# A graph attention layer on one core: attention times v in pairs of graphs, h transposed first in every step, and other first and last stages

### What does this kernel compute?

```python
h = jnp.maximum(_layernorm(x, axis=-1), 0.0)
q = (h @ Wq.T).reshape(B, N, 12, 32)
k = (h @ Wk.T).reshape(B, N, 12, 32)
v = (h @ Wv.T + bv).reshape(B, N, 12, 32)
a = jnp.einsum('bnhd,bmhd->bhnm', q, k) * SCALE + adj[:, None, :, :]
pad_mask = jnp.all(a == 0, axis=-1)
a = jnp.where(pad_mask[..., None], -jnp.inf, a)
a = jnp.nan_to_num(jax.nn.softmax(a, axis=-1))
o = jnp.einsum('bhnm,bmhd->bnhd', a, v).reshape(B, N, 384)
return x + o @ Wo.T + bo
```

### Which lines change?

On TensorE the transposes of h come first in a step. The attention of two graphs, s-5 and s-4, is multiplied with v in odd steps, in two banks, ahead of the scores; even steps have none. The output projection lags five graphs instead of four. ScalarE and VectorE take their parts of h ahead of those of o, and VectorE's rest of h comes ahead of the bias. In the beginning the weights of q and k are rounded a third at a time, those of q are loaded ahead of the third x, and the first projections are issued before a regular step. At the end the last three graphs, not two, are transposed by TensorE, and a written-out order (`finish`) replaces the last steps on TensorE, ScalarE and VectorE.

```diff
-USES = ["av", "h_t", "qk0", "o", "qk1", "qk2", "v"]
-AHEAD = {"av": -4, "h_t": 4, "o": -4, "v": 2}
-BY_PE = 2
+EVEN_USES = ["h_t", "qk0", "o", "qk1", "qk2", "v"]
+ODD_USES = ["h_t", "av0", "av1", "qk0", "o", "qk1", "qk2", "v"]
+USES = [(0, name) for name in EVEN_USES] + [(1, name) for name in ODD_USES]
+AHEAD = {"av0": -5, "av1": -4, "h_t": 4, "o": -5, "v": 2}
+BY_PE = 3
 LAST_TILES = (0, 2, 1)
...
+TURN, SCORE = "turn", "score"
+TILE_BANKS = {3: ((TURN, 2), (TURN, 0), (TURN, 0)), 2: ((SCORE, 0), (SCORE, 1), (SCORE, 2)),
+              1: ((SCORE, 0), (SCORE, 1), (SCORE, 2))}
+AV_BANKS = {6: (TURN, 3), 5: (TURN, 1), 4: (SCORE, 3), 3: (TURN, 3), 2: (TURN, 1)}
+LAST_AV_BANKS = ((TURN, 3), (TURN, 2), (SCORE, 0))
+O_BANKS = {7: (TURN, 0), 6: (TURN, 2), 5: (TURN, 1), 4: (TURN, 2), 3: (TURN, 0), 2: (SCORE, 3), 1: (TURN, 0)}
...
             def step(s):
                 if there(s + 3):
                     load_adj(s + 3)
-                if there(s - 4):
-                    store(s - 4)
+                if there(s - 5):
+                    store(s - 5)
                 if there(s + 10):
                     load_x(s + 10)
                 if there(s - 1):
                     put_aside(s - 1)
...
             load_x(0)
             load_x(1)
+            load_weights("q", wq_t)
             load_x(2)
-            load_weights("q", wq_t)
             load_weights("k", wk_t)
...
-            for s in range(-6, graphs):
+            for graph in range(4):
+                scale_of_h(graph)
+                root_of_h(graph)
+                make_h(graph)
+            scale_of_h(4)
+            root_of_h(4)
+            for s in range(-1, graphs - 2):
                 step(s)
+            normalise(graphs - 3)
+            add_bo(graphs - 4)
+            bias_v(graphs - 1)
+            add_bo(graphs - 3)
+            normalise(graphs - 2)
...
+            def attend_to(graph, ps):
                 pe.wait_ge(s_v_out, graph + 1)
                 for t in range(tiles):
                     last = attend_tile(graph, ps, t)
                 last.then_inc(s_av, 1)
+            def attend(s, name):
+                graph = s + AHEAD[name]
+                ps = bank(s, name)
+                pe.wait_ge(s_moved[graph % 2], landed(graph, 2))
+                attend_to(graph, ps)
...
+            def finish():
+                g = graphs
+                make_scores(g - 2)
+                product_out(g - 7, o_bank(g - 7))
+                pe.wait_ge(s_out, g - 7)
+                pe.wait_ge(s_attn, tiles * (g - 3) + 1)
+                turn_tile(g - 3, 0, 0)
+                make_scores(g - 1)
+                pe.wait_ge(s_moved[(g - 6) % 2], landed(g - 6, 2))
+                attend_to(g - 6, av_bank(g - 6))
+                pe.wait_ge(s_v_raw, g)
+                pe.wait_ge(s_moved[(g - 5) % 2], landed(g - 5, 2))
+                attend_to(g - 5, av_bank(g - 5))
+                pe.wait_ge(s_out, g - 6)
+                pe.wait_ge(s_attn, tiles * (g - 3) + 2)
+                turn_tile(g - 3, 1, 1)
+                pe.wait_ge(s_last_act, 1)
+                product_out(g - 6, o_bank(g - 6))
+                pe.wait_ge(s_last_act, 2)
+                pe.wait_ge(s_attn, tiles * (g - 3) + 3)
+                turn_tile(g - 3, 2, 2)
+                product_out(g - 5, o_bank(g - 5))
+                pe.wait_ge(s_biased, quads * g)
+                pe.wait_ge(s_fetched_last, DMA)
+                attend_to(g - 4, av_bank(g - 4))
                 for t in range(tiles):
+                    pe.wait_ge(s_attn, tiles * (g - 2) + t + 1)
+                    turn_tile(g - 2, t, t)
+                pe.wait_ge(s_last_act, 3)
+                attend_to(g - 3, av_bank(g - 3))
+                pe.wait_ge(s_out, g - 5)
+                product_out(g - 4, o_bank(g - 4))
+                product_out(g - 3, o_bank(g - 3))
+                pe.wait_ge(s_last_act, 5)
+                pe.wait_ge(s_last_dve, 1)
+                pe.wait_ge(s_out, g - 4)
+                attend_to(g - 2, av_bank(g - 2))
                 for n, t in enumerate(LAST_TILES):
+                    if n < tiles - 1:
+                        pe.wait_ge(s_last_scaled, n + 1)
                     else:
+                        pe.wait_ge(s_attn, tiles * (g - 1) + 1)
+                    turn_tile(g - 1, n, t)
+                pe.wait_ge(s_v_out, g)
+                pe.wait_ge(s_last_act, 6)
+                attend_tile(g - 1, last_bank(LAST_AV_BANKS[0]), LAST_TILES[0]).then_inc(s_av, 1)
+                product_out(g - 2, o_bank(g - 2))
+                pe.wait_ge(s_out, g - 3)
+                pe.wait_ge(s_last_act, 7)
+                attend_tile(g - 1, last_bank(LAST_AV_BANKS[1]), LAST_TILES[1]).then_inc(s_av, 1)
+                pe.wait_ge(s_last_dve, 2)
+                attend_tile(g - 1, last_bank(LAST_AV_BANKS[2]), LAST_TILES[2]).then_inc(s_av, 1)
+                pe.wait_ge(s_out, g - 2)
+                ps = o_bank(g - 1)
                 for n, t in enumerate(LAST_TILES):
+                    pe.wait_ge(s_o_lo, g + n)
                     for m, (a, b) in enumerate([(0, 0), (0, 1), (1, 0)]):
+                        last = nc.tensor.matmul(ps[:, 0:width], (o_hi, o_lo)[a][:, (g - 1) % 2, t, :],
                                                 (w_hi, w_lo)[b]["o"][:, t, :], start=(n == 0 and m == 0),
                                                 stop=(n == tiles - 1 and m == 2))
                 last.then_inc(s_o, 1)
...
             def step(s):
                 pair_ahead = there(first_of(s) + PAIR)
-                if there(s - 4):
-                    attend(s)
+                if there(s + 4):
+                    transpose_h(s)
+                if s % 2 and there(s - 5):
+                    attend(s, "av0")
+                    attend(s, "av1")
                 if there(s):
                     make_scores(s)
-                if there(s + 4):
-                    transpose_h(s)
                 if pair_ahead:
                     project_qk(s, 0)
-                if there(s - 4):
+                if there(s - 5):
                     project_out(s)
                 if pair_ahead:
                     project_qk(s, 1)
...
-            for s in range(-4, graphs):
+            transpose_h(-4)
+            transpose_h(-3)
+            project_qk(-2, 0)
+            project_qk(-2, 1)
+            transpose_h(-2)
+            project_qk(-2, 2)
+            project_v(-2)
+            project_qk(-1, 0)
+            transpose_h(-1)
+            project_qk(-1, 1)
+            project_qk(-1, 2)
+            project_v(-1)
+            for s in range(graphs - 2):
                 step(s)
-            attend(graphs)
-            turn_attn(graphs - 2)
-            project_out(graphs)
-            attend(graphs + 1)
-            project_out(graphs + 1)
-            attend(graphs + 2)
-            turn_last(graphs - 1)
-            project_out(graphs + 2)
-            attend_last(graphs + 3)
-            project_last(graphs + 3)
+            finish()
...
+            def round_weight(n, c):
+                if c == 0:
+                    act.wait_ge(s_weights[n], DMA)
+                nc.scalar.activation(w_hi[n][:, :, channels(n, c)], w_full[n][:, :, channels(n, c)], ACT.Copy,
                                      scale=scale if n == "q" else 1.0).then_inc(s_w_hi, 1)
...
             def step(s):
                 pair_ahead = there(first_of(s) + PAIR)
                 if there(s - 1):
                     exponentials(s - 1, (11,))
-                if there(s - 3):
+                if s % 2 == 0 and there(s - 3):
                     fetch(s - 3)
-                if there(s - 4):
-                    round_o(s)
                 if there(s + 1):
                     copy_v(s)
                 if there(s + 4):
                     round_h(s)
+                if s % 2 and there(s - 5):
+                    round_o(s - 5)
+                    round_o(s - 4)
                 if there(s):
                     exponentials(s, (0,))
                 if pair_ahead:
                     exponentials(s, range(1, 7))
                 if pair_ahead:
                     copy_qk(s, 1)
+                if s % 2 and there(s - 3):
+                    fetch(s - 3)
                 if there(s):
                     exponentials(s, (7, 8))
...
+            round_h(-4)
+            round_weight("q", 0)
+            round_h(-3)
+            round_weight("q", 1)
+            round_weight("q", 2)
+            for c in range(tiles):
+                round_weight("k", c)
+            copy_qk(-2, 0)
+            round_weight("v", 0)
+            copy_qk(-2, 1)
+            round_h(-2)
+            copy_qk(-2, 2)
+            for s in range(-1, graphs - 2):
                 step(s)
                 if s == 0:
-                    round_weight("o")
-            exponentials(graphs - 2, (11,))
-            fetch(graphs - 4)
-            round_o(graphs - 1)
-            exponentials(graphs - 1, range(0, 6))
```

(239 more changed lines are left out.)

71 lines of the change are left out of this document (14 added, 57 removed).

### What does the profiler show before the change?

The page is one execution under the profiler, slowest core; times in us unless marked ns, Lnnn a source line. Parts: engine busy times, 40 slices in busy tenths (PEclk is TensorE's granted clock), DMA queues, the critical chain, the costliest instruction groups (busy, mean ns, idle before and its releaser), DMA issues.

```text
span 1132.3 us, 37819 instructions
## 1 busy us (share of the span) xinstructions
PE 1099.1 (97%) x12312; PEld 1020.9 (90%) x12312; DVE 1058.2 (93%) x4234; ACT 890.3 (79%) x3849; POOL 825.7 (73%) x1159
## 2 busy tenths in 40 slices
PE   5799999999999999999999999999999999999986
PEld 4799999999999999999999999999999999999975
DVE  3899999999999999999999999999999999999995
ACT  3787887887887887887887887787887887887872
POOL 4587777777777777777777777777777777777752
PEclk9999999999999999999999999999999999999998
DMA  5377877877777778777777777777777777777763
GB/s 184 91 225 239 257 228 240 256 229 245 252 228 243 248 235 242 255 225 247 256 223 244 254 226 247 245 230 243 251 232 243 237 246 241 236 249 232 234 205 114
DMA packets 148099, 262.14 MB, mean 232 GB/s; under 512 B 16320, under 2 KB 131776, under 8 KB 147904
## 3 DMA queue, kind: packets, MB, share of 16 engines
q1 hardware_dynamic: 129904, 161.41, 41.7%
q10 hardware_dynamic: 18000, 98.31, 30.6%
HBM read 135.40 MB, written 124.26 MB: 229 GB/s over the span
## 4 chain that ended last, share of the span: by engine, by line
PE 92%; DMA 3%; DVE 2%; ACT 2%; SPq 1%; issue 1%; ACTq 0%
PE ps_turn L409 69%; PE ps_scores L457 9%; PE ps_turn L467 9%; PE ps_turn L422 5%; DMA aside<-turned 1%; ACT probs L624 1%; DVE scores L754 1%; DMA x_in<-in_x 1%; DMA attn_t<-aside 0%; DVE turned L772 0%; ACT o_hi L645 0%; SPq L229 0%; DVE o_lo L794 0%; ACT qk_t L601 0%; SPq L209 0%
## 5 line engine op out<-in xcount | busy, mean ns | idle before, releaser
L624 ACT ACTIVATE probs<-scores,minus_max 128x128 f32<-128x128 f32 x1536 | 597.3, 393 | 89.8 <-DVE minus_max L754 89.8
L317 POOL TENSOR_TENSOR probs<-probs,factor 128x512 f32<-128x512 f32 x381 | 385.7, 1040 | 270.6 <-DVE factor L787 270.6
L754 DVE CUSTOM_DVE_ANT_0 scores<-ps_scores,adj_in 128x128 f32<-128x128 f32 x1536 | 333.6, 286 | 4.6 <-PE ps_scores L457 4.5
L624 ACT ACTIVATION_READ_ACCUMULATOR probs<-scores,minus_max 128x1 f32 x1536 | 293.8, 191 | 0.0
L772 DVE STREAM_TRANSPOSE turned<-probs 128x1536 f32<-128x1536 f32 x126 | 222.9, 1769 | 0.0
L763 DVE TENSOR_REDUCE max_abs<-scores 128x12 f32<-128x1536 f32 x128 | 221.7, 1732 | 0.0
L409 PE MATMUL ps_turn<-h_hi,w_q_hi 128*128 128x256 f32 x576 | 167.0, 290 | 5.0 <-DVE h_lo L741 5.0
L409 PE MATMUL ps_turn<-h_hi,w_k_hi 128*128 128x256 f32 x576 | 166.3, 289 | 4.9 <-DVE h_lo L741 4.9
L409 PE MATMUL ps_turn<-h_hi,w_q_lo 128*128 128x256 f32 x576 | 162.7, 282 | 0.0
L409 PE MATMUL ps_turn<-h_lo,w_q_hi 128*128 128x256 f32 x576 | 162.5, 282 | 0.0
L409 PE MATMUL ps_turn<-h_hi,w_k_lo 128*128 128x256 f32 x576 | 162.0, 281 | 0.0
(11 more groups left out here) (69 smaller groups left out, 2375.2 us busy)
## 6 DMA issues: line engine op xcount, KB each, us to landing
aside<-turned SPq DMA_DIRECT2D x504, 192.0 KB, 5.3
attn_t<-aside ACTq DMA_DIRECT2D x125, 768.0 KB, 5.5
x_in<-in_x SPq DMA_DIRECT2D x128, 192.0 KB, 5.4
out_rows_dram<-out_rows SPq DMA_DIRECT2D x128, 192.0 KB, 4.6
adj_in<-in_adj SPq DMA_DIRECT2D x128, 64.0 KB, 5.2
attn_t<-aside SPq DMA_DIRECT2D x1, 768.0 KB, 4.5
w_q<-in_L_gnn_Wq SPq DMA_DIRECT2D x1, 576.0 KB, 5.2
w_k<-in_L_gnn_Wk SPq DMA_DIRECT2D x1, 576.0 KB, 6.7
```

Source lines behind the costliest of these rows:

```text
L317: nc.gpsimd.tensor_tensor(probs[:, b, of, :], probs[:, b, of, :], factor[:, b, of].unsqueeze(2).to_broadcast([128, quads, nodes]), ALU.mul ...
L624: last = nc.scalar.activation(probs[:, b, h, :], scores[:, b, h // quads, h % quads, :], ACT.Exp, scale=-1.0, bias=minus_max[:, b, h // qu ...
L754: last = nc.vector.tensor_tensor_reduce(out=scores[:, graph % 2, t, j, :], in0=ps_scores[j][:, t * nodes:(t + 1) * nodes], in1=adj_in[:, p ...
```

### How fast was the old version?

| | |
|---|---|
| median of 3 runs | 1135.81 us (1134.93 to 1136.28) |
| the profiled execution | 1134.16 us, span 1132.3 us |
| TensorE busy | 1099.1 us (97%) |
| VectorE busy | 1058.2 us (93%) |
| ScalarE busy | 890.3 us (79%) |
| GpSimd busy | 825.7 us (73%) |
| chain that ended last | TensorE 92%, DMA 3%, VectorE 2%, ScalarE 2% |
| TensorE waits, total | for h_rows 10.4 us, h_lo 9.8, o_lo 4.9, out_rows 2.8, attn_t 1.9 |

### What happened to the run time?

New time over old: 1.0122, so slower.

The changed kernel took 1149.7 us (median of 4 runs, 1147.74 to 1150.68) against 1135.51 us before: a ratio of 1.0122, 95% interval 1.0105 to 1.0140. It is 14 us slower, where 1114 us had been forecast. The profiled execution has a span of 1145.9 us against 1132.3.

What follows compares the result with a forecast made beforehand. The prediction took TensorE to bound the middle, VectorE close behind. From 1135.8 us it subtracted 12 for the middle, 4 for the beginning and 6 for the end: about 1114 us, range 1101 to 1127.

Steps and rivals of the forecast that it cites:

- TensorE sets the pace: Middle of the run: TensorE is the bound, busy all of 34.40 us against VectorE's 33.29, with 8.48 us a step.
- VectorE leaves 0.27 us a step: Middle: VectorE's work is unchanged, 8.21 of 8.48 us a step, so the gain can hardly exceed 0.27 us a step.
- The strongest way to slower: Each step's start: VectorE waits for ScalarE's rounding of h, 0.15 us beyond slack, about 1144 us; slower had chance 0.09.
- One turn between kinds of matmul saved for two steps, 0.2 us: Middle, TensorE: paired attention makes seven turns instead of eight in two steps, 0.2 us per pair of graphs, 12 us.
- The beginning, 4 us, and the end, 6 us: Beginning: q's weights loaded sooner, rounded in thirds, 4 us; end: one more graph transposed on TensorE, 6 us.

### Why was the prediction wrong?

**The main cause.** VectorE's rest of h, 0.44 us, was moved ahead of the bias (the addition of the bias to the scores), into a closed loop between VectorE and ScalarE that had little slack. The loop is: reciprocal of a graph, the work that VectorE has queued behind it, bias of the next graph, its exponentials on ScalarE, its reciprocal. From bias to reciprocal it takes 7.00 us, before and after. Before, VectorE filled that time, the rest of h included, and ScalarE's last exponential ended at 577.82 us, 0.03 us ahead of the reciprocal:

```profile
577.62 0.20 ACT L624 ACTIVATION_READ_ACCUMULATOR probs<-scores,minus_max 128x1 f32 x1
```

With the rest of h gone from there, VectorE stands idle 0.48 to 0.61 us for that exponential, so the 7.00 us stay. From reciprocal to bias it took 1.48 us a step before and takes 2.16 in odd and 1.23 in even steps now. Two steps went from 16.96 to 17.38 us, and the middle of the run lost 25.9 us. Moved back behind the bias in even steps alone, with all else of the change kept, that one instruction brought the kernel from 1149.7 to 1125.9 us, from 14.2 us above the kernel before to 7.6 below it. The kernel of before with nothing but h put first on TensorE, ScalarE and VectorE took 1161.08 us against 1133.49.

**TensorE sets the pace.** Right for the kernel before, where it is 92% of the chain that ended last. The prediction took it to hold after the change too, and there it failed: 4% after.

**VectorE leaves 0.27 us a step.** This is the step that failed. The prediction held that VectorE's unchanged work leaves 0.27 us of a step free, and so put the new order of its instructions at nothing in the sum. It went by VectorE's busy time (33.29 of 34.40 us) and asked only whether the work fits into a step. The work fitted, and still does: 32.15 us of 34.40 after the change. What counted was where in the step an instruction stands, and that cost 0.42 us for two steps, 25.9 us over the middle. In the kernel before, the loop's slack can be read from VectorE's timeline: the rest of o starts at 570.37 us, while the instruction ahead of it starts at 570.05 and the same instruction after the change frees the engine 0.10 us later, so about 0.22 us of the 1.48 were a wait. It was for ScalarE's rounding of o, which had itself stood idle for TensorE's attention:

```profile
569.85 0.49 ACT L645 ACTIVATE o_hi<-ps_turn 128x384 fp32r<-128x384 f32 x1 [0.51 <-PE ps_turn L467]
```

Two steps had some 0.44 us of slack by this, and two rests of h are 0.88; the 0.44 left over is near the 0.42 us that two steps grew.

**The strongest way to slower.** The prediction did name the place, the rest of h with the bias behind it, but as a wait for ScalarE's rounding of h, with 9 chances in 100 for slower. Its 1144 us came nearer to the measured 1149.7 than the forecast did, but partly by luck, as that wait is not there: VectorE waited for the rounded h in 7 steps only, 8.3 us in all. The waits rows of the changed kernel and of before (engine, line, waited for: total, times, longest) show where the loop closes:

```profile
ACT probs L703 <- DVE minus_max L860: 258.1, 127, 2.8
DVE inverse L885 <- ACT probs L703: 70.1, 125, 1.0
...
DVE h_lo L847 <- ACT h_hi L667: 8.3, 7, 2.8
```

```profile
ACT probs L624 <- DVE minus_max L754: 89.8, 128, 2.6
...
DVE inverse L779 <- ACT probs L624: 4.4, 13, 0.6
```

After the change ScalarE waits for VectorE's bias 127 times and VectorE for ScalarE's last exponential 125 times: each engine idles for the other once in every round, the sign of a loop. Before, the second wait came up 13 times. The 0.21 us a step were the instruction's run time, less the slack, not a wait in front of it.

**One turn between kinds of matmul saved for two steps, 0.2 us.** Right in kind, too large. With the pairs kept and h put back behind the scores, two steps took 16.84 us, so the pairs give 0.12 us, 7 us over the run instead of 12. The count held, seven turns instead of eight; the price was off. 48 attention matmuls back to back take 1.45 us where twice 24 took 2 x 0.79 = 1.58, which is 0.13 us for the turn saved. The prediction had 0.025 us for each further attention matmul (0.58 us over 23); the second 24 took 0.66 us, 0.0275 each, so less of the 0.79 was turn. The projection of v is still followed by matmuls on a part of the array, and that turn costs the same whichever they are: 0.27 us to the attention before, 0.27 us to the scores there. The Trainium skill, TensorEngine Tiling (Array Packing), section Key Properties, says that a change of tiling mode drains the engine; the trace agrees as far as time goes, with 0.27 us at that change against 0.175 within the projection. Putting h first moves a turn and saves none: behind v the transposes start after 0.17 us, but behind them attention or scores take 0.41 to 0.44, where the projections took 0.30. By itself this part had nothing to win on TensorE.

**The beginning, 4 us, and the end, 6 us.** Right, if a little small: 4.4 and 7.9 us. The scores of graph 0 start 4.4 us sooner, the first projection at 9.75 instead of 15.98 us. From the scores of graph 125 on, 36.9 us are left instead of 44.8. No store and load of the squares stand on the chain there any more, and TensorE keeps its granted clock at 1.00, where it had 0.87 in the last 43 us before, with idle stretches of up to 2.76 us.

With h behind the scores and the bias, and pairs, beginning and end kept, the kernel took 1115.04 us, 18.5 us less than the 1133.49 of the kernel before beside it; 22 us less had been forecast. By the spans it won 7.3 us in the middle, 4.7 in the beginning and 7.5 in the end, where 12, 4 and 6 had been counted. So the three terms of the sum were there; a fourth, what the new order of VectorE costs, had been left out of it.

### What carries over to other kernels?

A busy share tells whether work fits into a step, not whether an order does. Before an instruction is moved forward, look for the loop that runs from one step to the next through two engines, add up its parts from the timeline, and compare the sum with the step: what is put into the loop costs its full run time once the slack is gone, though the engine has idle time elsewhere. Two engines that each wait for the other once in every step are that loop, seen from both sides.

### What did the runs show that was not expected?

TensorE can look full while it follows. With h first and nothing else, it was busy 998.30 us of 1000 and yet 2% of the chain, in steps of 8.70 us where its own work had taken 8.48. Part of the time went into short stretches between matmuls that count as busy: in one such step the first matmul of the output projection had 0.26 us to the next instead of 0.175. The Trainium skill, Perfetto Trace Analysis, section Identifying the Most-Contended Engine, says that TensorE's busy share is no good measure of how near it is to its limit; the trace agrees, and here the chain of work told which engine led. The same section of the Trainium skill says to work first on the engine with the highest occupancy, and to judge TensorE by its share of peak operations and the busy share of its weight loads. By the weight loads TensorE (926.86 us of 1000) and VectorE (928.98) stand level and ScalarE (765.68) far behind, while the chain is 46% ScalarE and 29% VectorE; the ranking shows neither the loop nor ScalarE's part in it.
